# Three of eight PSUM copies per batch on VectorE instead of ScalarE, with TensorE's last three rounds spread over blocks 17, 19 and 21

## The diff under test

The first five rounds stay in blocks 11 to 15 with their copies on ScalarE. TensorE does the last three in blocks 17, 19 and 21 (before: 16, 17 and 18). VectorE copies them, as the last thing it does in its own blocks 15, 17 and 19, two blocks behind the number of the round's block.

```diff
-ROUND_AT = (11, 12, 13, 14, 15, 16, 17, 18)
+ROUND_AT = (11, 12, 13, 14, 15, 17, 19, 21)
+ACT_ROUNDS = 5
...
# ScalarE
-                if b + 1 < B and i in ROUND_AT:
+                if b + 1 < B and i in ROUND_AT[:ACT_ROUNDS]:
                     g_out(b + 1, ROUND_AT.index(i))
...
# VectorE
+            def round_copied(b, j, bank=6):
+                dve.wait_ge(s_g, b * ROUNDS + j + 1)
+                v.tensor_copy(g_all[:, :, :].rearrange("p y (a c) -> p y a c", a=2)[:, :, :, j * RC:(j + 1) * RC],
+                              ps[:, bank:bank + 2, 0:RC * HH].rearrange("p a (c y) -> p y a c", c=RC)).then_inc(s_gall, 1)
...
                 if i == 15:
                     gate_weights(b, link)
                     assert n_chain[0] == GATE_CHAIN, n_chain
+                if b + 1 < B and i + 2 in ROUND_AT[ACT_ROUNDS:]:
+                    round_copied(b + 1, ROUND_AT.index(i + 2))
```

## The computation

```python
h = _group_norm(x, gn1_w, gn1_b)
h = _afno(h, afno_w1, afno_b1, afno_w2, afno_b2)   # rfft2, 32x32 modes, two complex layers, irfft2, + input
h = h + residual
residual = h
h = _group_norm(h, gn2_w, gn2_b)
feats = _gelu(_c1(h, fe_w, fe_b))
shared = sum(_gelu(_c1(feats, shared_w[s], shared_b[s])) / 2 for s in range(2))
gf = feats.mean(axis=(2, 3))
...                                                # gate network: scores of 16 experts
vals, idx = jax.lax.top_k(scores, 4)
wts = jax.nn.softmax(vals / TEMPERATURE, axis=1)
out = shared
for e in range(NUM_EXPERTS):
    out = out + _gelu(_c1(feats, expert_w[e], expert_b[e])) * gate_w[:, e][:, None, None, None]
return out + residual
```

## Baseline

| | before |
|---|---|
| median of 3 runs | 1642.04 us |
| profiled execution, its own time | 1642.1 us |
| its span in the trace | 1640.4 us |
| TensorE matmul busy | 1497.9 us, 91% |
| VectorE busy | 1454.2 us, 89% |
| ScalarE busy | 1295.1 us, 79% |
| GpSimd busy | 90.7 us, 6% |
| chain that ended last | PE 52%, ACT 20%, issue 20%, DVE 3%, DMA 3% |
| granted TensorE clock, mean | 0.987 |

### Profiler output for the unedited kernel

The page is one execution under the profiler, slowest core; times in us unless marked ns, Lnnn a source line. Parts: engine busy times, 40 slices in busy tenths (PEclk is TensorE's granted clock), DMA queues, the critical chain, the costliest instruction groups (busy, mean ns, idle before and its releaser), DMA issues.

```text
span 1640.4 us, 43467 instructions
## 1 busy us (share of the span) xinstructions
PE 1497.9 (91%) x18000; PEld 636.2 (39%) x18000; DVE 1454.2 (89%) x1524; ACT 1295.1 (79%) x1487; POOL 90.7 (6%) x109
## 2 busy tenths in 40 slices
PE   4899999898899999999999999999999999999896
PEld 2445555455543343334333433333333334334211
DVE  3577777775799998999999999989999999999998
ACT  1345544444698999899999999998999999999997
POOL 2011100111010001000100100010001001000100
PEclk9899999999999999999999999999999999999999
DMA  9999999995825862675278257626762783575034
GB/s 211 206 222 231 229 236 236 238 236 127 192 26 129 204 151 38 176 178 111 64 183 220 33 129 193 158 41 167 174 125 53 186 215 44 130 189 148 5 103 128
DMA packets 202699, 248.68 MB, mean 152 GB/s; under 512 B 129032, under 2 KB 130384, under 8 KB 202544
## 3 DMA queue, kind: packets, MB, share of 16 engines
q1 hardware_dynamic: 198752, 236.15, 62.9%
q0 software_dynamic: 3792, 10.29, 2.0%
HBM read 162.51 MB, written 83.89 MB: 150 GB/s over the span
## 4 chain that ended last, share of the span: by engine, by line
PE 52%; ACT 20%; issue 20%; DVE 3%; DMA 3%; POOL 1%; SPq 0%; POOLq 0%; DVEq 0%; ACTq 0%; PEldq 0%
PE ps L610 33%; ACT y_buf L732 18%; PE ps L480 8%; PE ps L492 7%; DMA big_h<-x 3%; PE ps L468 2%; DVE big_h L985 1%; PE ps L440 1%; ACT big_f L678 1%; ACT g_all L673 1%; DVE big_h L838 1%; PE ps L450 0%; PE ps L519 0%; PE ps L546 0%; SPq L359 0%
## 5 line engine op out<-in xcount | busy, mean ns | idle before, releaser
L732 ACT ACTIVATE y_buf<-ps,w_sel 128x1024 f32<-128x1024 f32 x576 | 621.2, 1114 | 67.4 <-PE ps L610 67.4
L985 DVE SCALAR_TENSOR_TENSOR big_h<-y_buf,gate,big_h 128x2048 f32<-128x2048 f32 x288 | 667.0, 2347 | 4.6 <-ACT y_buf L732 2.4
L610 PE MATMUL ps<-big_f,w_sel 64*64 64x512 f32 x4608 | 597.7, 606 | 50.6 <-ACT y_buf L732 50.6
L985 DVE SCALAR_TENSOR_TENSOR big_h<-y_buf,big_h 128x2048 f32<-128x2048 f32 x144 | 326.5, 2287 | 8.3 <-ACT y_buf L732 5.6
L732 ACT ACTIVATE y_buf<-ps,w_cols 128x1024 f32<-128x1024 f32 x288 | 312.5, 1113 | 21.2 <-PE ps L610 21.1
L610 PE MATMUL ps<-big_f,w_sh 64*64 64x512 f32 x2304 | 301.6, 602 | 17.0 <-ACT y_buf L732 16.9
L610 PEld LDWEIGHTS ps<-big_f,w_sel 64*64 64x64 f32 x4608 | 136.0, 132 | 410.0 <-ACT y_buf L732 303.2
L838 DVE CUSTOM_DVE_ANT_0 big_h<-big_h 128x576 f32<-128x576 f32 x256 | 178.0, 755 | 42.2 <-DMA big_h<-x 37.3
L847 DVE SCALAR_TENSOR_TENSOR big_h<-big_h,alpha,ps 128x1024 f32<-128x1024 f32 x144 | 183.4, 1274 | 12.9 <-PE ps L480 12.5
L440 PE MATMUL ps<-big_h,c_by 64*64 64x384 f32 x1536 | 147.5, 516 | 27.8 <-DMA big_h<-x 27.7
L678 ACT ACTIVATE big_f<-ps,febias 128x1024 f32<-128x1024 f32 x144 | 159.5, 1107 | 13.6 <-PE ps L492 13.6
(11 more groups left out here) (139 smaller groups left out, 704.3 us busy)
## 6 DMA issues: line engine op xcount, KB each, us to landing
big_h<-x SPq DMA_DIRECT2D x128, 576.0 KB, 11.0
big_h<-x SPq DMA_DIRECT2D x144, 512.0 KB, 7.3
out<-big_h SPq DMA_DIRECT2D x144, 512.0 KB, 5.9
big_h<-modes_scratch SPq DMA_DIRECT2D x112, 64.0 KB, 3.5
modes_scratch<-big_f POOLq DMA_DIRECT2D x16, 256.0 KB, 6.9
modes_scratch<-big_f POOLq DMA_DIRECT2D x32, 128.0 KB, 7.1
w_sel<-p_experts SPq DMA_DIRECT2D x32, 32.5 KB, 1.7
big_h<-modes_scratch SPq DMA_DIRECT2D x4, 256.0 KB, 11.2
```

Of the source, the lines that this page charges most:

```text
L610: i = mm(ps[to, 2 * c + q, :], w[rows, :], big_f[rows, v * PAIR + p * BANK:v * PAIR + (p + 1) * BANK], start=True, stop=True)
L732: a(y_buf[m % YBUFS][:, :, c, :], ps[:, 2 * c:2 * c + 2, :], ACT.Gelu, bias=bias).then_inc(s_gelu, 1)
L985: stt(hv, y_buf[m % YBUFS].rearrange("p q j n -> p q (j n)"), 0.5 if i < SBLOCKS else gate[:, k:k + 1], hv, MUL, ADD)\
```

## On the chip

Run time went up by 0.65%.

The kernel after took 1651.28 us (median of 9 runs, 1647.07 to 1655.03) against 1642.04 us (median of 9, 1636.83 to 1645.90) for the kernel before on the same chip. The ratio worked out from all runs of both is 1.0065, with a 95% interval of 1.005 to 1.0081; the two medians alone give 1.0056. The kernel after is about 0.6% slower. The profiled execution took 1653.26 us, its span is 1651.6 us and the mean granted clock is 0.987 as before.

The account below looks back on a forecast made before the run. The prediction took the ring between TensorE and ScalarE as the limit around the change; seven batches, each about +0.7 us of throttling less 0.1 us saved, made +4 us and 1646 us, 8 times in 10 between 1634 and 1656 us.

Parts of the forecast that it names:

- a block with a round: Round blocks, 2.70 us against 2.365 us for a plain block: TensorE and ScalarE both full, a round costing 0.33 us more.
- taking the copy off ScalarE saves most likely nearly nothing: Round blocks: TensorE keeps the round, about 0.33 us stays; saving 0 to 1.0 us a batch, most likely near 0.
- the sum: Seven batches, 7 x (about +0.7 - 0.1) = +4 us, giving 1646 us.
- The price of VectorE's copy: Each of VectorE's three copies, 768 columns, about 0.92 us by the existing 1024-column copy's 1.225 us; 2.8 us a batch.
- VectorE's wait for the round of block 17: VectorE's first added copy waits for TensorE's round of block 17, some 1.4 us by estimate.
- its lateness: VectorE, from three copies and the wait for block 17's round, about 3 us behind where it was.
- The way from the lateness to the end: Once next-batch pieces start: three buffers let ScalarE run on for 2 to 2.5 us of VectorE's lag; about 0.7 us remains.
- That throttle: The rest of VectorE's lag, about 0.7 us a batch, throttles ScalarE once the buffers' 2 to 2.5 us are used.
- ScalarE can't win the loss back: While pieces of the next batch run, ScalarE is itself almost full and can't recover the about 0.7 us.
- VectorE's lag ends in its idle time around blocks 9 to 12: VectorE's lag of about 3 us ends in the idle time it has around blocks 9 to 12.

## Afterwards

### Why the range held and the mechanism of the loss was only half right

The main cause: VectorE, with three copies more, reaches the first `image` (its step that adds the inverse transform to the next batch's input) 2.62 us later in each of seven batches: 44.11 us after the landmark, ScalarE's first GELU of the gate in block 11, against 41.49 us. TensorE's next inverse transform, which stands in TensorE's order ahead of the second convolution half of block 29, waits for that image. Cutting only the width of VectorE's three copies, from 768 to 16 columns, took a batch from 152.17 to 150.30 us (13.1 us in seven) and the kernel from 1651.28 to 1635.25 us. That the copies' time is the cause is shown by that run. That it acts through this one wait is read from six traces; no run took the wait away and left the copies.

All measured kernels fit one sum. Where the wait for the image ends last, ScalarE's second half of block 29 starts 3.36 to 3.37 us after the image starts. Elsewhere the gap is longer (4.70, 4.70 and 3.43 us), and the image has room.

| kernel | image after landmark | block 29's second half | us a batch |
|---|---|---|---|
| before | 41.49 | 46.19 | 150.89 |
| all copies on ScalarE, rounds in 17, 19, 21 | 41.46 | 46.16 | 150.85 |
| VectorE's copies 16 columns wide | 42.17 | 45.60 | 150.30 |
| VectorE's copies one block later | 42.70 | 46.07 | 150.76 |
| the change | 44.11 | 47.47 | 152.17 |
| VectorE's copies, rounds in 16, 17, 18 | 44.24 | 47.60 | 152.30 |

The times in the two middle columns are us after the landmark. In the last three rows the image's time gives that of block 29's half (42.70 + 3.37, 44.11 + 3.36, 44.24 + 3.36). In all rows the half is as much later or earlier than in the kernel before as the whole batch is longer or shorter: 1.28 and 1.28 us later for the change, 0.12 and 0.13 us earlier for the later copies, 0.59 and 0.59 us earlier for the narrow ones. The batch is decided at that point.

Point by point:

- That a block with a round (TensorE's matmuls for an eighth of the next batch's `g_all`) and its copy is full on both TensorE and ScalarE was right. With the rounds spread and all eight copies on ScalarE, block 17 took 2.70 us and a batch 150.85 us.
- That taking the copy off ScalarE saves most likely nearly nothing (0.1 us a batch in the sum) was the step that failed on the side of the gain. It set the round's 0.81 us against the 0.48 us of slack of one block. With VectorE's copies cut to 16 columns the two blocks 17 and 18 took 4.84 us (784.69 to 789.53), against 4.73 us for two plain blocks before (799.44 to 804.17): a round without a copy on ScalarE costs 0.11 us and not 0.33 us. Block 17 took 2.52 us, and block 18 2.32 us, no more than the shorter of two plain blocks. The saving was 0.59 us a batch, 4.1 us in seven.
- The price of VectorE's copy, 0.92 us from the copy of 1024 columns, was 0.951 us. The microarchitecture page of the Trainium skill ("Vector Engine (DVE) Microarchitecture Reference", 5.2, Measured stream behaviour on trn2) has 1.0417 ns a column for one-source operations on VectorE. The two widths measured here agree: a copy of 16 columns took 174 ns, and (951 - 174) ns / 752 columns = 1.03 ns.
- VectorE's wait for the round of block 17, estimated at 1.4 us, was 1.11 us, and its lateness, about 3 us, was 2.62 us. The two don't just add to the loss. The wait with copies of 16 columns cost nothing: block 29's half came 3.43 us after the image, so the image was not what held it. The full copies one block later, without the wait, cost nothing against the kernel before (ratio 1.0006, 0.9984 to 1.0028). Both together cost 0.65%.
- The way from the lateness to the end was the step that failed on the side of the loss. The prediction had three `y_buf` buffers absorb 2 to 2.5 us, ScalarE throttled by the other 0.7 us, and no other path. (ScalarE writes these buffers, VectorE empties them.) That throttle exists, and it is larger: block 23 begins 0.59 us ahead of the kernel before with copies of 16 columns (799.23 - 769.81 = 29.42 us after the landmark against 30.01) and 0.69 us behind it with full ones, which makes 1.28 us where 0.7 was forecast. And another edge ends later still, the one from `image` to TensorE's inverse transform: in block 29 ScalarE waited 1.22 us for TensorE, 0.63 us before. The room in this edge was 4.70 - 3.36 = 1.34 us. The lateness uses all of it, and the rest, 2.62 - 1.34 = 1.28 us, is the loss of a batch against the kernel before. Against copies of 16 columns the loss is 1.87 us, 1.28 by the buffers' path and 0.59 more by this wait. With VectorE's three copies one block later in its order, ScalarE no longer waited for VectorE in blocks 19 to 23, and the half of block 29 still followed the image by 3.37 us.
- That ScalarE can't win the loss back while the pieces of the next batch run, in every second block from 26 on, was right. From block 29's half to block 31's it takes 5.77 us both before (46.19 to 51.96 us after the landmark) and after (47.47 to 53.24), and in block 10 of the next batch it is still 1.27 us late. VectorE's 69.90 busy us of the 70 from 680 us on are no sign of the loss, as they were 69.79 before.
- That VectorE's lag ends in its idle time around blocks 9 to 12 was right: it again waits 1.21 us there for ScalarE's last `features`, and leaves that wait 1.27 us later than before, no longer 2.62.
- The sum was 7 x (0.7 - 0.1) = +4 us; measured are 8.95 us in the trace's seven batches and 9.2 us between the medians. A batch gained 0.59 us where 0.1 was put, and lost 1.87 us where 0.7 was put: the sum missed 3.4 us of gain and 8.2 us of loss. That the two errors cancelled in part is luck, and it helped to keep the time inside the range of 1634 to 1656 us. The outcome, slower by over 0.5%, had been given a chance of 0.29, and a change within 0.5% one of 0.54.

The Trainium skill, "Perfetto Trace Analysis", Optimizing Scalar/DVE Operations, says that moving some work from VectorE to ScalarE may make sense where VectorE is saturated. This change went the opposite way, and the profile before had the sign of it: from 440 to 1640 us VectorE was busy 1157.14 of 1200 us, 3.6% idle. Of 4.85 idle us in one batch (776.48 to 927.49 us) 3.79 lay in blocks 9 to 15, ahead of the copies, and only 0.62 between there and the first `image` (791.80 to 818.00 us).

### What to carry to other kernels

Before giving work to the engine with the smaller wait total, look for the next point at which another engine waits for it in program order, and measure the room there: here it was 1.34 us, and three copies with one early wait made VectorE 2.62 us late. Slack of an engine counts where it lies; most of VectorE's idle time (3.79 of 4.85 us a batch) was ahead of the copies, and couldn't be used behind them. A wait placed on a nearly full engine and the work added to it share one margin: placing the same copies one block later, without the wait, was worth the whole loss here. A row in the list of waits that was not there before shows where to look, not what it costs: TensorE's waits for `image` were 43.3 us in the slower kernel and 44.8 us in the one with the later copies, which lost nothing.

### What the runs showed that was not expected

- A TensorE round of 0.81 us costs 0.11 us when the next block has no round and ScalarE doesn't copy it out, although a block has only 0.48 us of slack.
- The time ahead of the second stage, whose code is the same in all kernels, differs between the six traces: the first landmark lies between 469.15 and 476.84 us, 7.7 us or 0.5% of the kernel. In the kernels where no load came late the periods agree within some 0.2 us, so half a per cent is read more safely from the period of a batch than from two single times.
